# A graph network on one core: one-hots of edge destinations for 33 edge tiles in one VectorE operation

## The diff under test

One VectorE operation now makes the one-hots of three steps (33 tiles, the last one 22) instead of one step. Two buffers of three steps take the place of two buffers of one step. The first lies where the old ones lay, the second is a new tile of 1,320 words per partition, and for its room the memory kept for descriptors of GpSimd's transfers is set to 8,192 bytes. A batch is made one strip before the strip in which its first step runs. The order at the start changes: the one-hots of steps 3 to 5 and of steps 6 to 8 are each made in one piece, the latter ahead of the first strip's one-hots.

```diff
--- before.py
+++ after.py
@@ -29,6 +29,7 @@
 AP = AW + 1
 SLOTS = 2
 DST_SLOTS = 2
+DST_BATCH = 3
 CNT_BANKS = 3
 
 FIRSTS = -(-N_EDGES // WIN) - 1
@@ -326,6 +327,7 @@
             ov_col = sb(ctx, "picked_columns", [1, CHUNKS * OV], I32)
             pick_j, pick_col, pick_i = picked[:, 0, :], picked[:, 1, :], picked[:, 2, :]
 
+            dst_spare = sb(ctx, "dst_onehots", [P, ROW_TILES * DW], F32)
             h1_words = h1[:, 0, :].bitcast(BF16)
 
             def carver():
@@ -349,12 +351,12 @@
 
             sums = agg0[0:REC, 0:CW]
             at = CW
-            dst_oh = agg0[:, at:at + DST_SLOTS * RUN * DW].rearrange("p (b x) -> p b x", b=DST_SLOTS)
-            at += DST_SLOTS * RUN * DW
+            dst_oh = (agg0[:, at:at + ROW_TILES * DW], dst_spare[:, :])
+            at += ROW_TILES * DW
             piece = agg0[0:SK, at:at + CW // 2].bitcast(BF16)
             at += CW // 2
             iota_d = agg0[:, at:at + DW]
-            assert at + DW <= 4 * CW and LO_AT >= 5 * CW
+            assert at + DW <= 5 * CW and LO_AT >= 5 * CW and ROW_TILES == DST_BATCH * RUN
             at = LO_AT + PAIR * SG * P // 2
             ov_st = agg0[:, at:at + OV * AW // 2].bitcast(BF16)
             assert at + OV * AW // 2 <= COLS
@@ -661,14 +663,14 @@
                     V = nc.vector
                     steps = Steps(dve, s_chain)
 
-                    def dst_one_hots(i):
-
-                        if i >= DST_SLOTS:
-                            dve.wait_ge(s_step, i - DST_SLOTS + 1)
-                        k, t = i // 3, (i % 3) * RUN
-                        V.tensor_tensor(dst_oh[:, i % DST_SLOTS, :].rearrange("p (q w) -> p q w", q=RUN),
-                                        iota_d.unsqueeze(1).to_broadcast([P, RUN, DW]),
-                                        rel_d[:, k, t:t + RUN].unsqueeze(2).to_broadcast([P, RUN, DW]),
+                    def dst_one_hots(k):
+
+                        if k >= DST_SLOTS:
+                            dve.wait_ge(s_step, DST_BATCH * (k - DST_SLOTS + 1))
+                        n = RUN * min(DST_BATCH, STEPS - DST_BATCH * k)
+                        V.tensor_tensor(dst_oh[k % DST_SLOTS][:, 0:n * DW].rearrange("p (q w) -> p q w", q=n),
+                                        iota_d.unsqueeze(1).to_broadcast([P, n, DW]),
+                                        rel_d[:, k, 0:n].unsqueeze(2).to_broadcast([P, n, DW]),
                                         ALU.is_equal).then_inc(s_doh, 1)
 
                     def rows_before(b):
@@ -755,17 +757,17 @@
                     steps.then(last)
                     dve.wait_ge(s_iota, 1)
                     dst_one_hots(0)
-                    dst_one_hots(1)
                     block_starts(0)
                     block_starts(1)
-                    for i in range(2, LEAD):
-                        dst_one_hots(i)
-                        rows_before(i)
+                    dst_one_hots(1)
+                    for b in range(2, LEAD):
+                        rows_before(b)
                     keys(0)
                     for b in range(LEAD, BLOCKS):
                         last = rows_before(b)
                     steps.then(last)
                     row_indices(2, BLOCKS)
+                    dst_one_hots(2)
                     for u in range(STRIPS):
                         for c in range(CHUNKS):
                             if u == OV_AT[c]:
@@ -776,8 +778,8 @@
                             strips = min(PAIR, STRIPS - u)
                             dve.wait_ge(s_kout, 2 * (block_of(u + strips - 1) + 1))
                             one_hots(batch_at(u), SG * u, strips * SG)
-                        if u + LEAD < STEPS:
-                            dst_one_hots(u + LEAD)
+                        if (u + LEAD + 1) % DST_BATCH == 0 and LEAD + 1 < u + LEAD + 1 < STEPS:
+                            dst_one_hots((u + LEAD + 1) // DST_BATCH)
                         if u == 0:
                             dve.wait_ge(l_c, 16)
                             dve.wait_ge(s_ident, 1)
@@ -863,7 +865,7 @@
 
                     def attr_step(i):
 
-                        pe.wait_ge(s_doh, i + 1)
+                        pe.wait_ge(s_doh, i // DST_BATCH + 1)
                         k = i // 3
                         for m, (a, _) in enumerate(ATTR_PARTS):
                             if i == 3 * a:
@@ -882,7 +884,7 @@
                                         pe.wait_ge(s_sums, c - 1)
                                 last = nc.tensor.matmul(att_ps[c % 2][0:REC, a - c * CW:b - c * CW],
                                                         attr_i[:, k, t * REC:(t + 1) * REC],
-                                                        dst_oh[:, i % DST_SLOTS, q * DW + a - c0:q * DW + b - c0],
+                                                        dst_oh[k % DST_SLOTS][:, t * DW + a - c0:t * DW + b - c0],
                                                         start=opens, stop=True, skip_group_check=True)
                         last.then_inc(s_step, 1)
                         for c in range(CHUNKS):
@@ -1024,7 +1026,7 @@
                                 act.wait_ge(s_stk, 3 * c + 3)
                                 stacked_out(s6[:, c * CW:(c + 1) * CW], CW).then_inc(s_s6, 1)
                         if u == CHECK_AT:
-                            act.wait_ge(s_doh, STEPS)
+                            act.wait_ge(s_doh, -(-STEPS // DST_BATCH))
                             act.wait_ge(s_step, STEPS)
                             act.wait_ge(s_chk0, 1)
                             act.wait_ge(s_key, 2 * (BLOCKS + 1))
@@ -1762,7 +1764,7 @@
         "src": by_tile(src, 0, np.arange(N_NODES)),
         "dst": by_tile(dst, -1, np.arange(N_NODES)), "attr": attr, "consts": consts, "wpack": wpack, "mpack": mpack,
     }
-    nc = bacc.Bacc("TRN2", target_bir_lowering=False, num_devices=1)
+    nc = bacc.Bacc("TRN2", target_bir_lowering=False, num_devices=1, dynamic_dma_scratch_size=8192)
     ins = [nc.dram_tensor(n, a.shape, mybir.dt.from_np(a.dtype), kind="ExternalInput").ap() for n, a in arrays.items()]
     out = nc.dram_tensor("out", (N_NODES, D), F32, kind="ExternalOutput").ap()
```

## What the kernel has to compute

```python
def _gin_conv(x, src, dst, edge_attr, w1, b1, bn_w, bn_b, w2, b2, ew, eb):
    edge_emb = edge_attr @ ew.T + eb
    n = x.shape[0]
    agg_x = jax.ops.segment_sum(x[src], dst, num_segments=n) + x
    agg_e = jax.ops.segment_sum(edge_emb, dst, num_segments=n) + eb
    h = jnp.concatenate([agg_x, agg_e], axis=1) @ w1.T + b1
    mean = jnp.mean(h, axis=0)
    var = jnp.mean((h - mean) ** 2, axis=0)
    h = jax.nn.relu((h - mean) * jax.lax.rsqrt(var + BN_EPS) * bn_w + bn_b)
    return h @ w2.T + b2
h = jnp.maximum(_layernorm(x), 0.0)
for l in range(5):
    h = _gin_conv(h, src, dst, edge_attr, W1[l], B1[l], BNW[l], BNB[l], W2[l], B2[l], EW[l], EB[l])
    if l < 4:
        h = jax.nn.relu(h)
out = x + h
```

## The kernel as it stood

| what | before |
|---|---|
| median time of the runs | 633.62 us (633.28 to 634.35) |
| span of the profiled execution | 632.5 us |
| TensorE busy | 594.6 us (94%) |
| VectorE busy | 330.2 us (52%) |
| ScalarE busy | 252.7 us (40%) |
| GpSimd busy | 64.8 us (10%) |
| destination one-hots (line 669) | 74 operations, 49.4 us, from 7.4 to 129.5 us of the span |
| transfers issued by GpSimd (q0) | 1152 packets, 2.20 MB |

### Profiler output for the unedited kernel

One profiled execution on the slowest core, in us unless ns is written; L12 is line 12 of the kernel. 1 busy time (PEld: TensorE's weight loads), 2 busy tenths in 40 slices (PEclk: granted clock), 3 DMA queues, 4 the chain that ended last, 5 costly groups with the idle time before them and its releaser, 6 DMA issues.

```text
span 632.5 us, 13074 instructions
## 1 busy us (share of the span) xinstructions
PE 594.6 (94%) x5565; PEld 368.8 (58%) x5565; DVE 330.2 (52%) x688; ACT 252.7 (40%) x552; POOL 64.8 (10%) x68
## 2 busy tenths in 40 slices
PE   6789798989999989999999999999999999999996
PEld 5677687755566644744447644448544458444456
DVE  6999989979999946612214521116411118201124
ACT  0378967757666615502114311116111117011223
POOL 5650115411100000000000000000000000000004
PEclk9899999999999999999999999999999999999999
DMA  4990000000000000100000100000100000100024
GB/s 149 326 298 7 3 4 29 7 5 5 5 5 1 6 4 3 34 1 1 1 1 2 34 1 1 1 1 2 35 1 1 1 1 1 34 2 1 1 60 145
DMA packets 13321, 19.23 MB, mean 30 GB/s; under 512 B 2263, under 2 KB 7397, under 8 KB 13251
## 3 DMA queue, kind: packets, MB, share of 16 engines
q1 hardware_dynamic: 12099, 16.00, 8.3%
q0 software_dynamic: 1152, 2.20, 1.4%
HBM read 16.26 MB, written 1.60 MB: 28 GB/s over the span
## 4 chain that ended last, share of the span: by engine, by line
PE 57%; DMA 1%; DVE 1%; POOL 1%; ACT 1%; issue 0%; POOLq 0%; SPq 0%; DVEq 0%
PE bank L1399 41%; PE bank L1460 7%; PE bank L1435 6%; PE bank L1430 2%; DMA h_pieces<-x 1%; POOL h_pieces L1591 1%; DVE bn_stats L1615 1%; ACT h L1533 1%; PE bank L257 0%; DVE bn_small L1621 0%; PE bank L283 0%; ACT bn_small L1529 0%; POOLq L1354 0%; SPq L1373 0%; DVE bn_small L1626 0%
## 5 line engine op out<-in xcount | busy, mean ns | idle before, releaser
L1399 PE MATMUL bank<-adj,h_pieces 128*128 128x504 bf16 (+1 forms) x1372 | 263.5, 351 | 0.0
L1399 PEld LDWEIGHTS bank<-adj,h_pieces 128*128 128x128 f16 x1372 | 123.0, 97 | 141.4 <-issue 10.2
L1615 DVE BATCH_NORM_STATS2 bn_stats<-bank 128x6 f32<-128x504 f32 (+1 forms) x70 | 42.7, 627 | 221.1 <-PE bank L1435 220.6
L1002 ACT ACTIVATE adj<-bank 128x450 bf16<-128x450 f32 x175 | 95.0, 549 | 56.8 <-PE bank L860 53.6
L1514 ACT ACTIVATE h<-bank 128x504 f32<-128x504 f32 (+1 forms) x28 | 15.2, 544 | 226.5 <-PE bank L1399 226.5
L488 DVE TENSOR_TENSOR h<-iota_lo,h 128x1536 bf16<-128x1536 bf16 (+2 forms) x95 | 86.8, 914 | 10.0 <-PE bank L860 7.7
L494 PE MATMUL bank<-adj,h_pieces 128*128 128x450 bf16 x343 | 82.6, 352 | 1.1 <-POOL adj L625 1.1
L883 PE MATMUL bank<-h,adj 128*17 128x40 f32 (+11 forms) x1752 | 75.8, 202 | 7.7 <-DVE h L669 5.5
L852 PE MATMUL bank<-h 128*128 128x75 bf16 x1064 | 68.1, 199 | 15.7 <-DVE h L488 14.4
L852 PEld LDWEIGHTS bank<-h 128*128 128x128 bf16 x1064 | 55.0, 98 | 44.5 <-DVE h L488 22.9
L883 PEld LDWEIGHTS bank<-h,adj 128*17 128x17 f32 x1752 | 65.7, 101 | 12.7 <-DVE h L669 10.3
(11 more groups left out here) (163 smaller groups left out, 383.2 us busy)
## 6 DMA issues: line engine op xcount, KB each, us to landing
adj<-attr SPq DMA_DIRECT2D x1, 2524.5 KB
adj<-attr SPq DMA_DIRECT2D x1, 1963.5 KB, 14.7
weights<-wpack SPq DMA_DIRECT2D x5, 323.0 KB, 2.9
out<-h SPq DMA_DIRECT2D x6, 256.0 KB
adj<-attr SPq DMA_DIRECT2D x1, 1402.5 KB, 5.9
adj<-attr SPq DMA_DIRECT2D x2, 561.0 KB, 5.2
h<-mpack SPq DMA_DIRECT2D x5, 179.0 KB, 2.3
adj<-order SPq DMA_DIRECT2D x2, 202.0 KB, 2.5
```

The lines of the kernel that those rows point to most:

```text
L1002: nc.scalar.activation(out_view(u), bank_view(n % CNT_BANKS), ACT.Copy).then_inc(s_ev, 1)
L1399: last = nc.tensor.matmul(agg_ps[b][:, 0:w], hp[:, k, s, :], adj[:, k, c * LW:c * LW + w], start=(k == 0 and s == 0), stop=stop and s == p ...
L1615: V.bn_stats(stats[:, h, ds(c * 6, 6)], w1_bank(c, h)).then_inc(st_done, 1)
```

## Timing with the edit

The edit hardly moved the run time (-0.22%).

The changed kernel takes 632.89 us (median of 21 runs, 630.44 to 635.64), the kernel before 633.83 us beside it (633.27 to 635.54). The ratio, taken over all runs and not from the two medians alone, is 0.9978, 95% interval 0.9968 to 0.9988: 1.4 us faster, between 0.8 and 2.0. The forecast was 629.8 us, 3.8 us faster than the 633.62 us it started from.

A forecast was written before the change was run, and what follows sets the result against it. VectorE was taken to set the pace in strips 0 to 67, TensorE to bound later strips and layers. 633.6 - 3.7 (fewer operations) - 0.5 (slack, net) = 629.4 us, stated as 629.8 us, range 626.5 to 633.2.

The forecast's parts named there:

- VectorE sets the pace, so its time comes off one for one: Strips 0 to 67: VectorE, busy 9.90 of 10 us, sets the pace, so VectorE time taken out comes off the path.
- An operation fewer saves about 0.07 us, 0.15 us a batch, 3.7 us in all: Destination one-hots: one operation of 1.44 us replaces three costing 1.59, saving 3.7 us over 24 or 25 batches.
- Deeper buffers bring 0.5 us: Destination one-hot buffers: free four strips ahead instead of two, fewer waits; 0.5 us net after the 1.5 us lumps.
- The start is about even, the first one-hots 0.8 us later: Kernel start: first pair of strips gets its one-hots some 0.8 us later, but VectorE is then further ahead; about even.
- Smaller descriptor memory costs nothing: GpSimd's gathers: smaller descriptor memory costs nothing, since they are issued well ahead of their use.
- The lumps starve the counting products, 637 us: Counting products: some 24 batches each hold them up 0.15 us more than saved, about 637 us; slower by over 0.2%: 0.10.

## Review

### Why the prediction was wrong

The change made the kernel 1.4 us faster (ratio 0.9978, 0.9968 to 0.9988) where 3.8 us were forecast. The direction was right, the size was not, and the main cause is this: VectorE's time in the one-hot stretch was taken to be all on the path, while ScalarE sets the pace in a fifth of it, TensorE in another part, and TensorE follows closely in the rest. With two thirds of the destination one-hots left out of the changed kernel, VectorE is busy for 25.6 us less than in the kernel before, and the time came to 632.32 us, only 2.2 us below the kernel before (ratio 0.9965, 0.9940 to 0.9991).

Point by point:

- **VectorE sets the pace, so its time comes off one for one.** This is the step that failed. It was read from VectorE busy 9.9 of 10 us between 60 and 70 us, and from waits of TensorE's queue for the two kinds of one-hots of 10.0 and 6.2 us. In that same window ScalarE was busy for 9.8 us before the change and for all 10 us after it, and the 12 strips around it took 20.7 us in the changed kernel, with two thirds of the destination one-hots left out, and with part of TensorE's products left out alike. In the six strips from the 36th on TensorE was the limit: 8.85 us before, after and with the one-hots left out. The waits of 10.0 and 6.2 us are those of the weight loads' queue. The matmuls themselves waited for VectorE for 8.6 us between 30 and 130 us, 6.1 us after the change, and 3.5 us with two thirds of the destination one-hots left out.
- **An operation fewer saves about 0.07 us, 0.15 us a batch, 3.7 us in all.** Right on VectorE: 1.45 us from start to start instead of 1.59. With the same buffers and three operations again the kernel took 634.57 us, ratio to the one before 1.0004 (0.9989 to 1.0018), so that the merging is worth about 1.6 us (0.5 to 2.8), half of the 3.4 us that it takes from VectorE. The next 22 us of VectorE brought 0.8 us more, with an interval from 2.6 us more to 0.9 us less.
- **Deeper buffers bring 0.5 us.** Not seen, and not excluded: the kernel with three operations and all the rest of the change lies between 0.7 us faster and 1.1 us slower than the one before. TensorE no longer waits for destination one-hots, but longer for counting ones (6.1 us instead of 5.6), and VectorE's waits for a free buffer, 1.9 us before destination one-hots, came back as 2.1 us before counting ones.
- **The start is about even, the first one-hots 0.8 us later.** The first counting products came 1.2 us later, at 20.50 us instead of 19.30; about 0.4 us of it lies ahead of VectorE's first operation (5.16 us instead of 4.78, behind a transfer). With the third batch put behind the first counting one-hots they came at 19.02 us and the kernel took 633.45 us, ratio 0.9973 (0.9957 to 0.9990), which is not told apart from the changed kernel. But the next strips were still 0.6 to 0.9 us later than before the change, so what the start costs stays open, up to about 1 us.
- **Smaller descriptor memory costs nothing.** Right: alone it gave a ratio of 1.0001 (0.9983 to 1.0018).
- **The lumps starve the counting products, 637 us.** Did not happen.

The attempt to show it from the other side was to take products from TensorE, about 22 us at full clock. The kernel before fell by 0.6 us only (ratio 0.9991, 0.9972 to 1.0011), with VectorE busy for 95.6 of 100 us, TensorE's granted clock down from 0.98 to 0.87 and its matmuls' waits for VectorE up from 8.6 to 15.7 us. It fits engines that follow each other closely, each ready to take over as the limit. By an estimate from one trace the clock took about 9 and VectorE about 7 of the 18 us that fall into those 100 us. Open is what the waits of TensorE without a releaser are, 1.9 us after the change.

### What to carry to other kernels

When two engines hand work to each other through two buffers and both are busy for 90% or more of the stretch, neither's time should be expected to come off one for one; here a saving of 3.4 us of VectorE gave about 1.6. Read every engine of the window, not only these two: in the very window that was put down to VectorE, ScalarE was busy for 9.8 of 10 us, and it was the limit as soon as VectorE had a little less to do. The matmuls' own waits for the other engine (8.6 us here, not the 16.2 us of the weight loads) bound what less waiting can win, but 3.8 us would have passed that bound too. What settled it was the kernel that leaves out most of the suspected work. Count the instructions of a cut before its result is read: 296 products were 636 matmuls here. And compare many runs for an effect of 0.2%, since one pair of traces said 2.7 us where the runs said 1.4.

### What the runs showed of the hardware

- TensorE's clock takes part of what is taken from it. With 636 of its 5,565 matmuls left out the granted clock from 30 to 130 us went from 0.98 to 0.87, that is from 3 to 26 us at 1.2 GHz instead of 2.4, and the time hardly moved. The Trainium skill, "TensorE: Matmul & The Clock Gate", "Part 1: The HAM clock gate", has a block that sets the clock by how busy the array has been recently; these two windows agree, with 80.4 of 100 us busy at 0.87 against 88.8 at 0.98. A sum over 100 us does not order all kernels, though: the one with two thirds of the one-hots left out was busy for 91.4 us at 0.97.
- The clock goes with part of the spread of a kernel on one core: among the runs of the changed kernel are 630.59 us at a mean clock of 0.996 and 635.64 us at 0.984, but the fastest, 630.44 us, had 0.991. No difference of clock is seen behind the change: the mean clock is 0.991 over these 21 runs and 0.990 over 29 runs of the kernel before in a later series.
- Some operations of VectorE that run beside one of GpSimd are up to about 0.9 us longer. Timeline of the changed kernel, GpSimd and VectorE:

```profile
119.73 1.70 POOL L616 TENSOR_TENSOR h_pieces<-adj,h_pieces 128x512 f16<-128x512 f32 x1 [4.24 <-ACT h_pieces L982]
```

```profile
120.36 1.88 DVE L490 TENSOR_TENSOR h<-iota_lo,h 128x1536 bf16<-128x1536 bf16 x1
```

The same VectorE operation takes 0.95 us elsewhere, and before the change the longest destination one-hot took 1.54 us where the median is 0.61. All 7 of the 74 destination one-hots that were clearly longer than the median ran beside a GpSimd operation, but 30 others did too and were not longer. The change moved this lengthening more than it lessened it: before, it came to 5.2 us on destination one-hots and 2.0 on counting ones, and after to 0.3 and 6.7. What that cost is not shown.
